# Resampling stage: the leaky slope as one ScalarE operation, and both gathers of the image on GpSimd

**Profile.** The page is one execution under the profiler, slowest core; times in us unless marked ns, Lnnn a source line. Parts: engine busy times, 40 slices in busy tenths (PEclk is TensorE's granted clock), DMA queues, the critical chain, the costliest instruction groups (busy, mean ns, idle before and its releaser), DMA issues.

```text
span 704.5 us, 13136 instructions; the slowest of 8 cores (701.3 to 704.5 us)
## 1 busy us (share of the span) xinstructions
PE 655.6 (93%) x5064; PEld 457.4 (65%) x5064; DVE 452.0 (64%) x786; ACT 341.5 (48%) x730; POOL 268.0 (38%) x269
## 2 busy tenths in 40 slices
PE   6978999999999999999999878689998999999997
PEld 3444554555545454555568666379998999999962
DVE  3767778778787878773442535666325888855653
ACT  3543444535344444535535666724225777723234
POOL 2245576565656656566764000350002333300000
PEclk9989999999999999999999999999999999999998
DMA  7100000000000000000000000000000000000003
GB/s 205 38 0 1 1 1 1 0 1 1 1 1 1 1 0 1 1 1 1 2 1 0 1 3 1 1 1 1 1 1 1 2 2 3 2 1 1 2 0 120
DMA packets 6373, 7.20 MB, mean 10 GB/s; under 512 B 2335, under 2 KB 4008, under 8 KB 6312
## 3 DMA queue, kind: packets, MB, share of 16 engines
q1 hardware_dynamic: 6312, 6.37, 3.2%
HBM read 4.26 MB, written 2.10 MB: 9 GB/s over the span
## 4 chain that ended last, share of the span: by engine, by line
PE 72%; issue 12%; DVE 10%; ACT 3%; DMA 1%; POOL 1%; SPq 0%; DVEq 0%; ACTq 0%
PE banks L430 15%; PE banks L399 11%; PE banks L378 6%; PE banks L480 5%; PE banks L695 5%; PE banks L726 4%; DVE mx L1122 4%; PE banks L402 4%; PE banks L738 2%; PE banks L686 2%; PE banks L410 2%; PE banks L677 1%; PE banks L347 1%; PE banks L678 1%; PE banks L679 1%
## 5 line engine op out<-in xcount | busy, mean ns | idle before, releaser
L1499 POOL TENSOR_TENSOR evens<-evens,E 128x512 f32<-128x512 f32 x144 | 184.5, 1281 | 99.3 <-ACT E L896 86.5
L896 ACT ACTIVATE E<-banks 128x512 f32<-128x512 f32 x256 | 132.6, 602 | 131.1 <-PE banks L402 131.1
L1122 DVE TENSOR_REDUCE mx<-banks 128x2 f32<-128x1024 f32 x128 | 156.8, 1225 | 55.3 <-PE banks L379 54.3
L430 PE MATMUL banks<-E,g 128*64 128x512 f32 x512 | 124.1, 606 | 0.0
L1551 POOL CAST XgH<-XhH 66x132 fp32r<-66x132 f32 x64 | 26.4, 414 | 124.4 <-issue 67.5
L378 PE MATMUL banks<-PhH,ThH 64*128 64x512 f32 x128 | 60.1, 470 | 14.2 <-DVE mx L1122 14.2
L1169 DVE TENSOR_TENSOR banks<-E,banks 128x512 f32<-128x512 f32 x88 | 60.4, 687 | 16.5 <-ACT E L896 16.4
L430 PEld LDWEIGHTS banks<-E,g 128*64 128x64 f32 x512 | 31.2, 136 | 58.7 <-issue 48.3
L378 PEld LDWEIGHTS banks<-PhH,ThH 64*128 64x128 f32 x128 | 23.9, 187 | 68.3 <-DVE mx L1122 59.0
L379 PE MATMUL banks<-PhH,ThH 64*128 64x512 f32 x128 | 60.1, 469 | 0.0
L399 PE MATMUL banks<-ThH,PhH 64*128 64x512 f32 x256 | 52.8, 407 | 0.1
(11 more groups left out here) (253 smaller groups left out, 1357.4 us busy)
## 6 DMA issues: line engine op xcount, KB each, us to landing
X_sb<-x SPq DMA_DIRECT2D x8, 256.0 KB, 7.9
out<-oo SPq DMA_DIRECT2D x8, 256.0 KB, 2.2
w<-w SPq DMA_DIRECT2D x1, 576.0 KB, 9.3
w<-w SPq DMA_DIRECT2D x1, 288.0 KB, 7.6
wkvc_sb<-wkv SPq DMA_DIRECT2D x1, 128.0 KB
dnm_sb<-dnm SPq DMA_DIRECT2D x1, 69.0 KB
wlast_sb<-wlast SPq DMA_DIRECT2D x1, 65.0 KB
wth_sb<-wth SPq DMA_DIRECT2D x1, 64.0 KB, 1.9
```

What stands on the lines that cost most here:

```text
L430: last = pe.matmul(psYH[h * CB:(h + 1) * CB, :], g32[:, i + h, :], E32[:, (T + h) % NE, :], start=i == 0, stop=i == MC - 2)
L896: act.activation(E32[:, T % NE, :], psS[T % NS], ACT.Exp).then_inc(exp_done, 1)
L1122: v.reduce_max(mx8[:, j % 2, t:t + 2, k], psA[:, :].rearrange("p (t m) -> p t m", t=2), AX.X).then_inc(a_used, 1)
L1499: pool.tensor_tensor(evens[:, :], evens[:, :], E32[:, T % NE, :], ALU.add).then_inc(pool_sum, 1)
```

**Timings so far.**

- time, median of 3 (lowest to highest): 707.62 us (705.66 to 736.42)
- time of the profiled execution: 706.27 us
- its span on the slowest core: 704.5 us
- TensorE busy in the span: 655.6 us (93%)
- VectorE busy: 452.0 us (64%)
- ScalarE busy: 341.5 us (48%)
- GpSimd busy: 268.0 us (38%)
- granted clock, share of full, by core: 0.984 to 0.988

**Computes.**

```python
# x: (8, 128, 64, 64); H and W are 66 after the convolution
x = conv(x, w, padding 2) + b_conv + bias
x = _sep_pass(x, up_filter, axis=2, up=2, pad=(9, 8), gain=2)   # 12 taps
x = _sep_pass(x, up_filter, axis=3, up=2, pad=(9, 8), gain=2)
x = where(x >= 0, x, 0.2 * x) * sqrt(2)                          # the leaky slope
x = _sep_pass(x, down_filter, axis=2, down=2)
x = _sep_pass(x, down_filter, axis=3, down=2)
```

**Change tried.** The slope becomes one activation with the function Prelu (scale sqrt(2), alpha 0.2), which ScalarE writes straight into Yt, in the 64 rounds and in the 11 small ones. The VectorE operation, the tiles Rl and RlR and their semaphores go. The gather of the low part, so far on ScalarE, follows that of the high part on GpSimd. On ScalarE:

```diff
@@ small rounds (past), ScalarE
-                            act.wait_ge(ry_done, g - 1)
-                        act.activation(RlR[0:k, g % 2, :], bank[4 + g % 2][0:k, 0:HU], ACT.Relu, scale=0.8 * GAIN).then_inc(rr_done, 1)
+                            act.wait_ge(r3_ready, g - 1)
+                        act.activation(YtR[0:k, g % 2, :], bank[4 + g % 2][0:k, 0:HU], ACT.Prelu, scale=GAIN, alpha=0.2).then_inc(ry_done, 1)
@@ rounds, ScalarE
-                def gathered(G, s):
-
-                    act.wait_ge(s1_ready, max(G - 1, 0))
-                    act.activation(XgL[0:HC, s, :, :], XhL[:, :, 2 * G:2 * G + 2].rearrange("p w c -> p c w").bitcast(f32), ACT.Copy).then_inc(xgL_done, 1)
...
                 def relus(G, s):
                     act.wait_ge(s2_ready, G + 1)
-                    act.wait_ge(y_done, max(G - 1, 0))
-                    act.activation(Rl[:, s, :], bank[2 + 2 * s][:, 0:2 * HU], ACT.Relu, scale=0.8 * GAIN).then_inc(relu_done, 1)
+                    act.wait_ge(s3_ready, max(G - 1, 0))
+                    act.activation(Yt[:, s, :], bank[2 + 2 * s][:, 0:2 * HU], ACT.Prelu, scale=GAIN, alpha=0.2).then_inc(y_done, 1)
```

On VectorE and GpSimd:

```diff
@@ small rounds (past), VectorE
-                    if g < NRG:
-                        k = chans(g) * NR
-                        v.wait_ge(rr_done, g + 1)
-                        if g >= 2:
-                            v.wait_ge(r3_ready, g - 1)
-                        v.scalar_tensor_tensor(out=YtR[0:k, g % 2, :], in0=bank[4 + g % 2][0:k, 0:HU], scalar=0.2 * GAIN, in1=RlR[0:k, g % 2, :],
-                                               op0=ALU.mult, op1=ALU.add).then_inc(ry_done, 1)
@@ rounds, VectorE
-                def leaky(G, s):
-                    v.wait_ge(relu_done, G + 1)
-                    v.wait_ge(s3_ready, max(G - 1, 0))
-                    v.scalar_tensor_tensor(out=Yt[:, s, :], in0=bank[2 + 2 * s][:, 0:2 * HU], scalar=0.2 * GAIN, in1=Rl[:, s, :],
-                                           op0=ALU.mult, op1=ALU.add).then_inc(y_done, 1)
...
                         rest(G + 2, s)
-                        leaky(G + 1, 1 - s)
                         keep(G, s, slice((j * 2 + s) * 2, (j * 2 + s) * 2 + 2))
@@ rounds, GpSimd
                     pool.wait_ge(s1_ready, max(j * 2 + (s - 1), 0))
                     pool.tensor_copy(XgH[0:HC, s, :, :], XhH[:, :, slice((j * 2 + s) * 2, (j * 2 + s) * 2 + 2)].rearrange("p w c -> p c w")).then_inc(xgH_done, 1)
+                    pool.tensor_copy(XgL[0:HC, s, :, :], XhL[:, :, slice((j * 2 + s) * 2, (j * 2 + s) * 2 + 2)].rearrange("p w c -> p c w")).then_inc(xgL_done, 1)
```

More of the change, by code:

```diff
@@ L192, in build @@
         Xcr, ax = place("Xcr", ax, [C, HC, NR // 2, 2])
-        RlR, ax = place("RlR", ax, [RC * NR, 2, HU])
         YtR, ax = place("YtR", ax, [RC * NR, 2, HU])
@@ L199, in build @@
         S1L, at = place("S1L", at, [128, 2, 2 * HU], f32r)
-        Rl, at = place("Rl", at, [128, 2, 2 * HU])
         Yt, at = place("Yt", at, [128, 2, 2 * HU])
@@ L239, in build @@
             iv_ready iv_act iv_dve of_ready sq_done sqs_ready root_done xa_done il_ready il_act il_dve ik_ready abs_done xb_done
-            fir_step r1_ready rr_done ry_done r3_ready zr_done z_added zero2 p2H_done p2L_done c2_ready c2_done xt_ready xt_act xt_dve xgH_done xgL_done s1_ready s1h_done s1_done s2_ready relu_done
+            fir_step r1_ready ry_done r3_ready zr_done z_added zero2 p2H_done p2L_done c2_ready c2_done xt_ready xt_act xt_dve xgH_done xgL_done s1_ready s1h_done s1_done s2_ready
             y_done s3_ready z_done s4_ready s4_act s4_dve
@@ L246, in build @@
          iv_ready, iv_act, iv_dve, of_ready, sq_done, sqs_ready, root_done, xa_done, il_ready, il_act, il_dve, ik_ready, abs_done, xb_done,
-         fir_step, r1_ready, rr_done, ry_done, r3_ready, zr_done, z_added, zero2, p2H_done, p2L_done, c2_ready, c2_done, xt_ready, xt_act, xt_dve, xgH_done, xgL_done, s1_ready, s1h_done, s1_done, s2_ready, relu_done,
+         fir_step, r1_ready, ry_done, r3_ready, zr_done, z_added, zero2, p2H_done, p2L_done, c2_ready, c2_done, xt_ready, xt_act, xt_dve, xgH_done, xgL_done, s1_ready, s1h_done, s1_done, s2_ready,
          y_done, s3_ready, z_done, s4_ready, s4_act, s4_dve,
@@ L1036, in relus @@
                     act.wait_ge(s2_ready, G + 1)
-                    act.wait_ge(y_done, max(G - 1, 0))
-                    act.activation(Rl[:, s, :], bank[2 + 2 * s][:, 0:2 * HU], ACT.Relu, scale=0.8 * GAIN).then_inc(relu_done, 1)
+                    act.wait_ge(s3_ready, max(G - 1, 0))
+                    act.activation(Yt[:, s, :], bank[2 + 2 * s][:, 0:2 * HU], ACT.Prelu, scale=GAIN, alpha=0.2).then_inc(y_done, 1)
                 act.wait_ge(xg_padded, 1)
-                act.wait_ge(xt_dve, XT)
-                gathered(0, 0)
-                gathered(1, 1)
                 saved(0, 0)
-                gathered(2, 0)
                 saved(1, 1)
-                gathered(3, 1)
                 relus(0, 0)
@@ L1052, in layer2 @@
                         saved(G + 2, s)
-                        if G + 4 < NGR:
-                            gathered(G + 4, s)
                         relus(G + 1, 1 - s)
@@ L1375, in layer2 @@
                 rest(1, 1)
-                leaky(0, 0)
                 for j in range(NGR // 2 - 1):
@@ L1380, in layer2 @@
                         rest(G + 2, s)
-                        leaky(G + 1, 1 - s)
                         keep(G, s, slice((j * 2 + s) * 2, (j * 2 + s) * 2 + 2))
-                leaky((NGR - 1), 1)
                 keep((NGR - 2), 0, slice(C - 4, C - 2))
```

**Estimate beforehand.** TensorE was taken to bound the resampling stage. Gains of 1.6 and 0.45 us less a cost of 0.4 made 1.7 us off the profiled 706.3, so 704.7; predicted 704.8 us, between 701.5 and 708.0.

**After the run.** Change in run time: -0.26%.

| | before | after |
|---|---|---|
| time, median | 706.67 us (18 runs) | 704.7 us (18 runs, lowest 703.55) |
| ratio | | 0.9974, 95% interval 0.9962 to 0.9986 |
| span of the slowest core | 704.5 us | 702.4 us |
| busy: VectorE, ScalarE, GpSimd | 452.0, 341.5, 268.0 us | 428.5, 328.8, 290.7 us |

The kernel is 1.8 us shorter (0.26% of 706.67), and the interval of the ratio excludes no change. The median of before has more runs here than the one stated earlier.

The account below looks back on a forecast made before the run.

Parts of the forecast that it names:

- TensorE bounds the stage: Resampling stage: TensorE is the bound, busy 87.15 of 89.00 us, and none of its matmuls is changed.
- The step from the lateness to the time: Resampling rounds: with the slope 0.8 us early, every round takes 1.32 us, 0.025 under the mean; 62 times, 1.6 us.
- The end: Last round of the resampling stage: its exposed slope shortens by 0.45 us.
- The start: Start of the resampling stage: the first gathers, now two in a row on GpSimd, cost 0.4 us.
- The way to the other side: Convolution: slope and bias functions share no table, some twenty loads lengthen the chain, kernel near 718 us; no separate chance.
- The second gather on GpSimd: Resampling rounds: GpSimd gets a second gather of about 412 ns, so 0.82 us a round, which fits in 1.345 us.

**Why the prediction of 704.8 us was right.**

The prediction's terms came to 1.7 us less than the 706.3 us of one profiled execution, and it gave 704.8 us. The kernel took 704.7 us, a ratio of 0.9974 (0.9962 to 0.9986). The stage itself became 2.0 us shorter where the clock stayed full. That the forecast lies within 0.1 us of the time is in part luck: the terms were 0.3 us short of the stage's gain, and the 706.3 us that they were taken from lies 0.4 us under the median of before, 706.67.

**The main cause.** In the kernel before, the leaky slope was made in two operations that came behind the gather of the low part on ScalarE. It ended 0.05 us ahead of the third product's weight load, which should by then have been under way, so every second round took about 1.37 us instead of 1.32. Turning only the order of two ScalarE operations (the slope ahead of the gather), with all the work as before, cut the stage from 90.3 to 88.9 us. That is 1.4 of the 2.0 us by which the change cut it. In each pair of rounds both loads are late, but only one of them costs time. In the kernel before, core 6:

```profile
577.83 0.29 PE L688 MATMUL banks<-S1H,upL_sb 128*128 128x276 f32 x1
577.90 0.58 PEld L695 LDWEIGHTS banks<-dnw_sb,Yt 128*69 128x69 f32 x8
...
579.15 0.28 PE L688 MATMUL banks<-S1H,upL_sb 128*128 128x276 f32 x1
579.27 0.57 PEld L695 LDWEIGHTS banks<-dnw_sb,Yt 128*69 128x69 f32 x8
```

The load at 577.90 came 0.07 us after the start of the matmul ahead of it, and its round took 1.32 us (577.10 to 578.42); the load at 579.27 came 0.12 us after, and its round took 1.37 us (578.42 to 579.79). In the kernel after, the load starts with that matmul (both at 576.64).

Another 0.5 us is the last slope, which no other work hides. In the kernel before, core 6:

```profile
622.03 0.29 PE L688 MATMUL banks<-S1H,upL_sb 128*128 128x276 f32 x1
...
622.36 0.40 ACT L1038 ACTIVATE Rl<-banks 128x276 f32<-128x276 f32 x1 [0.78 <-PE banks L688]
622.79 0.45 DVE L1362 SCALAR_TENSOR_TENSOR Yt<-banks,Rl 128x276 f32<-128x276 f32 x1 [0.41 <-ACT Rl L1038]
623.29 0.57 PEld L695 LDWEIGHTS banks<-dnw_sb,Yt 128*69 128x69 f32 x8 [0.61 <-DVE Yt L1362]
```

In the kernel after, core 3, the last two rounds' loads are listed as one stretch with no idle time:

```profile
618.72 0.29 PE L686 MATMUL banks<-S1H,upL_sb 128*128 128x276 f32 x1
618.72 1.35 PEld L693 LDWEIGHTS banks<-dnw_sb,Yt 128*69 128x69 f32 x16
...
619.04 0.40 ACT L1031 ACTIVATE Yt<-banks 128x276 f32<-128x276 f32 x1 [0.78 <-PE banks L686]
```

From the start of the last matmul of the second product to the end of the slope it is 1.21 us before (622.03 to 623.24) and 0.72 us after (618.72 to 619.44), 0.49 less. The last 0.1 us lies at the start, told below.

**That TensorE bounds the stage was right.** 23.5 us of VectorE's work went, and GpSimd's grew by 22.7 us, for a gain of 2 us. In every kernel without the wait a round took 1.32 us, with VectorE busy for 78.0 us of an 89 us stretch (the gather alone moved) or for 56.5 (only the slope made one operation).

**The step from the lateness to the time was right, with sizes a little off.** The prediction took 0.025 us a round, 1.6 us in all; with the order alone turned the stage lost 1.4. It had the slope 0.8 us early; the slope ended 1.39 us after the start of the last matmul of the second product in the kernel before (576.46 to 577.85) and 0.73 after in the new one (576.64 to 577.37), so 0.66 us earlier, which is still far more than the wait. That the cost comes once in two rounds was shown by making it larger: a spare copy on ScalarE that put the slope back by 0.31 us made rounds of 1.32 and 1.67 us in turn, 9.1 us in the stage, half of the 19 us (62 times 0.31) that a delay in each round would cost. Behind a late third product TensorE's next work is a first product. ScalarE saves its result before it makes the next slope, and that slope is for the third product two rounds after the late one, so the lateness goes round with TensorE once in two rounds.

**The end was right.** The last slope was to be 0.45 us shorter, its VectorE half; it was 0.49 us shorter.

**The start was the step that missed.** The two first gathers, one after the other on GpSimd, were to cost 0.4 us. They do: with the gather alone moved, the first third product came 0.4 us later (4.8 or 4.9 us after the last transposed rows, not 4.4 or 4.5). What was left out is that the first slope lies bare too, as the last one does. The first weight load of a third product shows it, in the kernel before, core 6, and in the kernel after, core 3:

```profile
538.96 0.57 PEld L695 LDWEIGHTS banks<-dnw_sb,Yt 128*69 128x69 f32 x8 [0.38 <-DVE Yt L1362]
```

```profile
537.06 0.64 PEld L693 LDWEIGHTS banks<-dnw_sb,Yt 128*69 128x69 f32 x8
```

The last transposed rows start at 534.5 and 532.7, so this load comes 4.5 us after them in the kernel before and 4.4 in the kernel after; it comes 4.0 us after them with the slope alone changed and 4.8 with the gather alone moved. The matmul behind it comes at 4.5 in both kernels, since it starts with a load that was waited for and 0.13 us after one that was not. So the start gives 0.1 us and does not cost 0.4, and the sum is 1.4 + 0.5 + 0.1 = 2.0 us, not 1.7. The time of the slowest core hides this: it also holds the clock's changes, of 1.5 us in this very stage on two cores.

**The halves don't add up, and the gather was not needed.** The slope alone, as one operation, took 2.3 us off the stage, the gather alone, moved to GpSimd, 1.0, both together 2.0: either ends the rounds' wait, and once it is gone the gather on GpSimd only costs its 0.3 us at the start. Times agree with that, though their intervals overlap: 703.86 us with the slope alone, 705.16 with the gather alone, against 706.04 for the kernel before beside them.

**The way to the other side didn't come.** It was that the new function would need its own table, loaded again and again between the operations of the convolution. The profiles list nine table loads of 1283 ns on ScalarE in the kernel before and nine after, at the same operations, and none in the convolution or the resampling. The Trainium skill, in "ScalarE: Activation LUTs", section "Table sets: the hidden batching unit", says that cheap functions (relu, copy, identity) are in every set. That the convolution's Identity and the Copy ran between slopes with no load agrees with it, and the count shows that Prelu needed none here either. The Trainium skill, in "ScalarE: Activation LUTs", section "Step-by-step: what each stage is for", has a rate of one element per cycle regardless of the function. The traces agree: with the gather still ahead of it on ScalarE, as in the kernel before, Prelu took 387 ns where Relu had taken 386. The 401 ns of the new kernel's slope come from its place among ScalarE's operations, as the last section shows.

**The second gather on GpSimd was as cheap as taken**: 409 ns a round against 412 for the first, and 420 for the same copy on ScalarE before. The Trainium skill's "GPSIMD Engine Reference", section "Engine selection", calls GpSimd's operations with one input roughly line-rate, and this row agrees. GpSimd still waited 30.3 us for TensorE between 545 and 620 us.

**What to carry to other kernels.**

Where an engine is busy without a gap, look at when its weight loads start: one that starts 0.05 us after its operand is written, and not with the matmul ahead of it, is a wait that the idle times don't list. Not all of the lateness need cost time: here a load that came 0.07 us late cost nothing, and one that came 0.12 us late cost 0.05. In a double-buffered loop a small lateness may be paid once in two rounds, and turning two operations of a helper engine may take it away without moving any work. Price the first and the last round apart: what is hidden in the middle lies bare at both ends.

**What the runs showed of the hardware that was not expected.**

ScalarE's operations overlap their neighbours: where nothing is waited for, operations of about 0.40 us start 0.31 us apart. In the kernel with the spare copy on ScalarE the copy (128 x 256), of 0.41 us, starts at 577.17 and the next operation, half of the slope (128 x 276), at 577.48. A spare operation thus costs less than its own duration.

The slope's ScalarE operation took 0.38 or 0.39 us when it started before the operation ahead of it had ended, and 0.40 us when it started after, in all six kernels and whether it was Relu or Prelu. In the kernel before it starts at 576.98 behind a gather that ends at 577.08, and takes 0.39; with the order turned it starts at 577.07 behind a save that ended at 577.04, and takes 0.40. It starts there at the same moment as VectorE's S1L operation, which reads PSUM too, but that is not the reason: the last slope of the kernel after (619.04) also took 0.40, while VectorE was idle (from 618.77 to 619.53).

In the profiled execution of the kernel after, cores 1 and 5 had a lower clock in the first rounds, here core 5 (length, busy us and count of PE, PEld, DVE, ACT, POOL; then granted clock, DMA share, GB/s):

```profile
534.00:538.00 4.00, 2.85 (x24) 2.64 (x25) 0.91 (x3) 1.59 (x4) 3.08 (x10) 0.87 0.02 4
538.00:542.00 4.00, 4.00 (x40) 4.00 (x39) 1.75 (x5) 1.64 (x5) 1.55 (x5) 0.71 0.00 0
542.00:546.00 4.00, 4.00 (x55) 4.00 (x54) 2.62 (x7) 2.44 (x7) 2.35 (x7) 1.00 0.00 0
```

A mean of 0.71 of full speed says that part of those 4 us ran at 1.2 GHz and the rest at 2.4. Ahead of the fall TensorE had been idle for part of the stage's start. The stage took 89.9 us there and 88.3 on cores with the same start and a full clock, and no core of the five other profiles had a lower clock in it, though their starts had waits like it. What decides it stays open.
